# Cross attention with turned fp32 queries and keys in four row groups, and the mask addition and maximum in one instruction a head and tile

**Profile.** How to read it: one execution, slowest core, us unless ns; L and a number is a source line. 1 busy time by engine, 2 the same in 40 slices (tenths; PEclk the granted TensorE clock), 3 DMA queues, 4 the chain that set the end, 5 groups by cost and what they waited for, 6 DMA issues and landing times.

```text
span 960.2 us, 14343 instructions; the slowest of 8 cores (950.4 to 960.2 us)
## 1 busy us (share of the span) xinstructions
PE 711.9 (74%) x5288; PEld 390.1 (41%) x5288; DVE 692.1 (72%) x1381; ACT 546.3 (57%) x813; POOL 306.5 (32%) x301
## 2 busy tenths in 40 slices
PE   0376699999979975767876266646788678688877
PEld 0245333333323343645653124435233455355645
DVE  6868688888989558688875869756797665655452
ACT  4746268888758852746774236647366445244543
POOL 4846000000720307335752645446007323100000
PEclk9987589999979966678787557858598667666969
DMA  8100400000000040030010000220000510300000
GB/s 231 44 1 1 111 1 2 2 1 1 1 1 2 1 106 1 1 84 1 1 44 14 10 28 0 87 75 1 1 2 1 107 43 1 97 17 26 1 1 13
DMA packets 13927, 27.84 MB, mean 29 GB/s; under 512 B 834, under 2 KB 10018, under 8 KB 13602
## 3 DMA queue, kind: packets, MB, share of 16 engines
q1 hardware_dynamic: 13858, 26.93, 10.8%
HBM read 26.61 MB, written 0.32 MB: 28 GB/s over the span
## 4 chain that ended last, share of the span: by engine, by line
PE 42%; DVE 28%; ACT 7%; issue 5%; POOL 4%; DVEq 4%; POOLq 3%; ACTq 0%
PE ps L1212 7%; PE ps L1184 7%; DVE mx L1834 6%; PE ps L1160 5%; PE ps L1111 3%; PE ps L1119 3%; PE ps L1295 3%; DVE arena L1936 2%; DVE mx L1939 2%; PE ps L1173 2%; DVE q L1730 1%; PE ps L1309 1%; POOL xs L674 1%; PE ps L1528 1%; DVE arena L2098 1%
## 5 line engine op out<-in xcount | busy, mean ns | idle before, releaser
L1834 DVE TENSOR_REDUCE mx<-ps 128x1 f32<-128x1024 f32 x160 | 193.7, 1218 | 32.0 <-PE ps L1160 32.0
L908 ACT ACTIVATE work<-ps 128x512 f32<-128x512 f32 x320 | 186.0, 594 | 51.7 <-PE ps L1184 46.6
L1184 PE MATMUL ps<-arena 112*128 112x512 bf16 (+1 forms) x384 | 124.6, 360 | 3.2 <-ACT arena L926 2.2
L1212 PE MATMUL ps<-work,values 128*32 128x256 f32 (+2 forms) x1344 | 109.9, 399 | 0.8 <-ACT oT L934 0.5
L1160 PE MATMUL ps<-arena 112*128 112x512 bf16 x320 | 104.0, 413 | 7.6 <-DVE mx L1834 4.6
L1119 PE MATMUL ps<-ident,stk 128*112 128x128 bf16 x640 | 61.4, 274 | 40.1 <-DVE stk L1765 25.8
L1111 PE MATMUL ps<-weights,work 96*128 96x288 bf16 (+5 forms) x276 | 77.2, 446 | 17.3 <-DVE arena L2098 10.5
L1119 PEld LDWEIGHTS ps<-ident,stk 128*112 128x112 bf16 x640 | 56.5, 178 | 49.6 <-DVE stk L1765 32.4
L1184 PEld LDWEIGHTS ps<-arena 112*128 112x128 bf16 x384 | 35.3, 99 | 82.0 <-issue 38.2
L784 POOL TENSOR_TENSOR arena<-arena,mx 128x1232 f32<-128x1232 f32 x20 | 45.1, 2256 | 57.7 <-DVE mx L1939 57.3
L926 ACT ACTIVATE arena<-ps 2x512 bf16<-2x512 bf16 (+2 forms) x44 | 30.6, 695 | 56.6 <-PE ps L1173 56.6
(11 more groups left out here) (219 smaller groups left out, 1463.9 us busy)
## 6 DMA issues: line engine op xcount, KB each, us to landing
arena<-in_wrows_dram SPq DMA_DIRECT2D x5, 648.0 KB, 7.7
stk<-in_wrows_dram SPq DMA_DIRECT2D x5, 648.0 KB, 9.8
bias_row<-in_bias_dram SPq DMA_DIRECT2D x2, 1584.0 KB, 12.8
arena<-in_wctxT_dram SPq DMA_DIRECT2D x2, 1296.0 KB, 10.9
sw_row<-weight_scales_dram SPq DMA_DIRECT2D x2, 864.0 KB, 5.3
weights<-in_wfc_dram SPq DMA_DIRECT2D x4, 432.0 KB, 9.8
sw_row<-weight_scales_dram SPq DMA_DIRECT2D x2, 720.0 KB, 4.3
arena<-in_wkvT_dram SPq DMA_DIRECT2D x2, 648.0 KB, 6.0
```

The costliest lines, as they stand in the source:

```text
L908: act.activation(probs[0:kn, slot, half * 512:(half + 1) * 512], ps[0:kn, half, :], ACT.Exp).then_inc(at.exp_done, 1)
L1184: ins = pe.matmul(ps[0:kn, half, (q % 2) * SQ:(q % 2) * SQ + w], kk[0:SK, h, k0:k0 + kn], qstk[0:SK, h, q0:q0 + w], start=True, stop=True)
L1212: ins = pe.matmul(ps[32 * q:32 * q + VW, 6, o0:o0 + SQ], value_columns(vals, kn, kt, units[i].block(q)[0]), probs[0:kn, slot, q * SQ:(q + ...
L1834: dve.tensor_reduce(mx[:, j, i, 0:1], src, AX.X, ALU.max).then_inc(at.pass1_free, 1)
```

**Starting point.**

| what | value |
|---|---|
| time, median of 3 runs (lowest to highest) | 960.89 us (959.7 to 961.21) |
| the profiled execution's own time | 962.0 us |
| its span, slowest of 8 cores | 960.2 us (cores 950.4 to 960.2) |
| TensorE matmul busy | 711.9 us (74%) |
| VectorE busy | 692.1 us (72%) |
| ScalarE busy | 546.3 us (57%) |
| GpSimd busy | 306.5 us (32%) |
| chain that ended last | PE 42%, DVE 28%, ACT 7%, issue 5%, POOL 4% |

**Computes.**

```python
h = layer_norm(x, ln2_g, ln2_b, 1e-05)
q8, s, sm = quant_act(h)
q = quant_linear(q8, s, sm, wq2, bq2).reshape(b, n, H, D)   # acc * (s * sw) + b
k = (cond @ wk2.T + bk2).reshape(b, t, H, D)
v = (cond @ wv2.T + bv2).reshape(b, t, H, D)
logits = jnp.einsum('bqhd,bkhd->bhqk', q, k) / jnp.sqrt(D) + mask
p = jax.nn.softmax(logits, axis=-1)
a = jnp.einsum('bhqk,bkhd->bqhd', p, v)
```

**Modification.** Queries and keys of the cross attention are computed turned (head dimension in partitions): four heads of 18 rows stand at partitions 0, 32, 64 and 96 of one fp32 tile, each a product of 32 weight columns by up to 512 rows of activations. The scale of each row of x is spread over all partitions by a product of TensorE and a copy; VectorE multiplies by it, ScalarE applies the weight scale and the bias of the partition. A unit is now four heads by two tiles; its scores are eight fp32 products of 18 rows, from four row groups into four banks. Mask addition and maximum are one `tensor_tensor_reduce` for each head and tile. The probabilities are transposed and copied in four pieces through two banks, not in two through four. The bias and the weight scales in turned form are loaded by extra transfers.

```diff
+            def cross_keys_and_values():
+                for g in range(NB):
+                    for c in range(CT):
+                        for r in range(NB):
+                            o0 = (NB * g + r) * D
+                            pe.matmul(ps[32 * r:32 * r + VW, 4 + g // 2, 256 * (g % 2):256 * (g % 2) + S2], wkv[:, c, o0:o0 + VW],
+                                      ctxT_sb[:, c, :], start=(c == 0), stop=(c == CT - 1), skip_group_check=True)
...
+            def spread_token_scales(l, k):
...
+                for t in range(min(4, LAYER_TILES[l])):
+                    ins = pe.matmul(ps[:, 3, t * P:(t + 1) * P], sc[:, 4 * k + t:4 * k + t + 1].to_broadcast([P, P]), identf[:, :],
+                                    start=True, stop=True)
+                ins.then_inc(at_cross.scale_mm, 1)
+
+            def turned_queries(l, b):
+                g, half = q_blocks[l][b]
+                tiles = min(4, LAYER_TILES[l])
+                if b < 4:
+                    pe.wait_ge(at_cross.keys_ready, l + 1)
+                else:
+                    pe.wait_ge(at_cross.q_scaled, q_block_base[l] + b - 3)
+                for c in range(CT):
+                    k = KQ if c == CT - 1 else KC
+                    for r in range(NB):
+                        o0 = O_Q2 + (NB * g + r) * D
+                        ins = pe.matmul(ps[32 * r:32 * r + VW, 4 + b % 4, 0:tiles * P], w1T[0:k, c, o0:o0 + VW],
+                                        dims(q8T[0:k, c, 4 * half:4 * half + tiles], "p t n -> p (t n)"),
+                                        start=(c == 0), stop=(c == CT - 1), skip_group_check=True)
+                ins.then_inc(at_cross.q_mm, 1)
...
             # TensorE, cross_attend
-                def pass1(unit, n, step):
-                    pe.wait_ge(at.pass1_free, n * at.steps + step + 1)
-                    for k in range(2):
-                        h, t = unit.tile(2 * step + k)
-                        ins = pe.matmul(ps[:, 4 + step % 2, 256 * k:256 * k + S2], qstk[0:SK, h, t * P:(t + 1) * P],
-                                        kstk2[0:SK, h, 0:S2], start=True, stop=True)
+                def scores(unit, n):
+                    pe.wait_ge(at.pass1_free, n + 1)
+                    pe.wait_ge(at.q_ready, q_block_base[l] + q_blocks[l].index((unit.g, unit.pair // 2)) + 1)
+                    for a in range(QT):
+                        t = QT * unit.pair + a
+                        for r in range(NB):
+                            ins = pe.matmul(ps[:, r, 256 * a:256 * a + S2], qT[l][32 * r:32 * r + D, unit.g, t * P:(t + 1) * P],
+                                            kT[32 * r:32 * r + D, unit.g, :], start=True, stop=True)
                     ins.then_inc(at.pass1_ready, 1)
+                def turn_probs(slot, n, b):
+                    k0, kn = at.key_tiles[b // 2]
+                    if n * 4 + b >= 2:
+                        pe.wait_ge(at.probs_ready, n * 4 + b - 1)
+                    for i in range(4):
+                        ins = pe.transpose(ps[0:kn, 4 + b % 2, i * P:(i + 1) * P], masked[:, slot, 4 * (b % 2) + i, k0:k0 + kn], identf[:, :])
+                    ins.then_inc(at.et_ready, 1)
                 def step(s, unit, count, on):
-                    if on(-1):
-                        pass1(unit(-1), count(-1), 0)
-                        pass1(unit(-1), count(-1), 1)
                     if on(2):
                         pe.wait_ge(at.e_ready, count(2) + 1)
-                        for kt, (k0, kn) in enumerate(at.key_tiles):
-                            if on(3):
-                                pe.wait_ge(at.probs_ready, 2 * count(3) + kt + 1)
-                            for t in range(NT):
-                                ins = pe.transpose(ps[0:kn, 2 * kt + t // 4, (t % 4) * P:(t % 4 + 1) * P],
-                                                   masked[:, (s - 2) % 4, t, k0:k0 + kn], identf[:, :])
-                            ins.then_inc(at.et_ready, 1)
+                        turn_probs((s - 2) % 4, count(2), 0)
+                        turn_probs((s - 2) % 4, count(2), 1)
                     if on(-1):
-                        pass1(unit(-1), count(-1), 2)
-                        pass1(unit(-1), count(-1), 3)
+                        scores(unit(-1), count(-1))
+                    if on(2):
+                        turn_probs((s - 2) % 4, count(2), 2)
+                        turn_probs((s - 2) % 4, count(2), 3)
...
             # ScalarE
+                for b, (g, half) in enumerate(q_blocks[l]):
+                    w = min(4, nt) * P
+                    block_of = qT[l][:, g, half * 512:half * 512 + w]
+                    act.wait_ge(at_cross.q_scaled, q_block_base[l] + b + 1)
+                    act.activation(block_of, block_of, ACT.Identity, bias=turned_bias[:, l, g:g + 1],
+                                   scale=turned_sw[:, l, g:g + 1]).then_inc(at_cross.q_ready, 1)
                 def step(s, unit, count, on):
                     at = at_cross
-                    if on(3):
-                        j = (s - 3) % 2
-                        act.wait_ge(at.pv_done, count(3) + 1)
-                        for kt in range(2):
-                            act.wait_ge(at.et_ready, 2 * count(3) + kt + 1)
-                            act.activation(probs[0:MK, 2 * j + kt, :], dims(ps[0:MK, 2 * kt:2 * kt + 2, :], "p a n -> p (a n)"),
-                                           ACT.Copy).then_inc(at.probs_ready, 1)
                     if on(4):
...
                         act.activation(oT[:, 0:256], ps[:, 6, 0:256], ACT.Copy).then_inc(at.ot_ready, 1)
+                    if on(2):
+                        j = (s - 2) % 2
+                        act.wait_ge(at.pv_done, count(2) + 1)
+                        for b in range(4):
+                            act.wait_ge(at.et_ready, 4 * count(2) + b + 1)
+                            act.activation(probs[0:MK, 2 * j + b // 2, (b % 2) * 512:(b % 2 + 1) * 512], ps[0:MK, 4 + b % 2, :],
+                                           ACT.Copy).then_inc(at.probs_ready, 1)
...
             # VectorE, cross_attend: mask_scores
-                    for st in range(at.steps):
-                        two = dims(ps[:, 4 + st % 2, :], "p (k n) -> p k n", k=2)
-                        t = units[i].tile(2 * st)[1]
-                        dve.wait_ge(at.pass1_ready, n * at.steps + st + 1)
-                        dve.tensor_tensor(masked[:, slot, 2 * st:2 * st + 2, :], two[:, :, 0:S2],
-                                          mask_sb[:, t:t + 2, :], ALU.add).then_inc(at.pass1_free, 1)
-                    dve.drain()
-                    dve.tensor_reduce(mx4[:, slot], masked[:, slot], AX.X, ALU.max).then_inc(at.max_ready, 1)
+                    t = QT * units[i].pair
+                    dve.wait_ge(at.pass1_ready, n + 1)
+                    for q in range(NB):
+                        for a in range(QT):
+                            ins = dve.tensor_tensor_reduce(masked[:, slot, QT * q + a, :], ps[:, q, 256 * a:256 * a + S2], mask_sb[:, t + a, :],
+                                                           1.0, LOWEST, ALU.add, ALU.max, mx4[:, slot, QT * q + a:QT * q + a + 1])
+                    ins.then_inc(at.pass1_free, 1)
+                    dve.drain().then_inc(at.max_ready, 1)
...
             # VectorE, queries: in place of the scaling, the splits and the copies of stacks, tile by tile
+                for b, (g, half) in enumerate(q_blocks[l]):
+                    w = min(4, nt) * P
+                    dve.wait_ge(at_cross.scale_ready, 2 * l + half + 1)
+                    dve.wait_ge(at_cross.q_mm, q_block_base[l] + b + 1)
+                    dve.tensor_tensor(qT[l][:, g, half * 512:half * 512 + w], ps[:, 4 + b % 4, 0:w],
+                                      token_scale[:, half * 512:half * 512 + w], ALU.mult).then_inc(at_cross.q_scaled, 1)
```

More of the change, by code:

```diff
@@ L229, in __init__, with xattn_stack @@
                 self.inT_act = sem(f"{name}_inT_act")
-def xattn_stack(nc, x, ctxT, mask, wrows, wfc2, bias, lng, lnb, wkvT, bkv, w23T, wctxT, out, scratch):
+def xattn_stack(nc, x, ctxT, mask, wrows, wfc2, bias, tbias, lng, lnb, wkvT, bkv, w23T, wctxT, out, scratch):
     with ExitStack() as ctx:
@@ L476, in xattn_stack @@
         kv = {k: {n: sem(f"{k}_{n}") for n in ("kv_mm", "kv_x", "kv_hi", "kv_left", "kv_mid", "kv_stk", "kv_tr", "kv_done")}
-              for k in ("cross", "vip")}
-        st_qkv, st_q2 = Stage("qkv", sem, keys=True), Stage("q2", sem)
+              for k in ("vip",)}
+        st_qkv = Stage("qkv", sem, keys=True)
         st_q3, st_out = Stage("q3", sem, turned=True), Stage("out", sem, turned=True, stacked=False)
@@ L485, in xattn_stack @@
         vip_units = [Unit(u, False) for u in range(UNITS[1])]
+        cross_units = [[FourHeads(g, pair) for g in range(NB) for pair in range(t // QT)] for t in LAYER_TILES]
```

(53 more changed lines are left out.)

145 lines of the change are left out of this document (75 added, 70 removed).

**After the run.** Change in run time: -2.4%.

The changed kernel takes 938.0 us (median of 4 runs) against 960.74 us of the kernel before, run beside it: a ratio of 0.9758, 95% interval 0.9738 to 0.9777. It is faster by 2.4%, 22.7 us. One of the four runs, 948.82 us, had the cores of one die at a lower granted clock; such runs are left out of the ratios and of the times of the experiments, and without it the median here is 937.8 us. The profiled execution took 935.95 us by its own time.

A forecast was written before the change was run, and what follows sets the result against it. The prediction took VectorE and TensorE to share the limit where the change acts. From 960.9 us it took 27 off the path and added 1 for the score loop, giving 935 us, range 920 to 955.

The forecast's parts named there:

- The path: Cross queries up to the first score product: 19 us saved in layer 0, 8 in layer 1, 27 in all.
- The fused instruction: Score loop on VectorE: eight instructions, 318 ns plus 80 each, 3.2 us a unit against 3.3, so break-even.
- The turned score loop: Score loop in the new layout: same eight products and transposes on TensorE, about break-even, 1 us allowed as loss.
- the coupling that the prediction named: Score loop on ScalarE: exponentials follow the copies of the unit ahead more tightly; with slightly costlier copies, 1 us.
- The sum: Whole kernel: 960.9 - 27 + 1 = 935 us; faster by over 0.2% given 0.87.
- The predicted loop of +1 us: Score loop: expected to break even, with 1 us added for ScalarE's copies and the tighter exponentials.
- The rival: Score loop: fused instruction passes its columns twice, 716 ns, 48 us lost, 982 us; slower by over 0.2% given 0.10.

**Why the prediction was right in its sum, and wrong in two of its terms.**

The kernel became faster, from 960.7 to 938.0 us, mainly because the cross queries no longer pass through bf16 stacks. With the splits, the stack transposes and the copies of the queries left out of the old kernel, and nothing else changed in it but what the score products read and the waits that named the removed steps, it took 935.6 us against 961.6.

**The path: right.** The prediction took 27 us off the way to the first score product, 19 in layer 0 and 8 in layer 1. The traces show 20.7 and 6.8, together 27.5 us, of which the keys' products (8.7 us on the chain in layer 1) now hold a part. The assumption that products into four column groups hide in each other held: the 96 products of the queries, 432 ns each, were busy for 6.4 us in all.

**The fused instruction: mis-sized.** The prediction gave it 318 ns and 80 ns for handing out the maximum, 3.2 us a unit, the same as the four additions and the maximum before. One takes 314 ns, but they start 0.235 us apart and the read of the accumulator (84 ns) hides: 8 x 0.235 = 1.9 us, 1.4 less than 3.3. A duration is not an interval between starts. The old kernel's rows could have told it: two additions of 308 columns, 471 ns each, stood on the chain with 0.86 us together. Put into the old kernel alone, the fused instruction made it 13.9 us faster (947.65 against 961.56 us), since VectorE set its score loop, busy for 79 of 100 us.

**The turned score loop: mis-sized the other way.** The prediction allowed 1 us, on the ground that TensorE has the same eight products and the same transposes. The loops of the changed kernel are 8.7 us longer in layer 0 and 8.9 in layer 1 than those of the old layout with the same fused instruction (98.7 and 33.5 against 90.0 and 24.6 us). TensorE's own work on the products did not grow: 17.0 us busy in layer 0, against 19.4 for the bf16 stacks. One thing that changed is who waits for them: VectorE was idle for 17.1 us ahead of its instructions on their account, against 10.8 in the old layout with the fused instruction. The old loop had them in four pieces over two banks, between VectorE's pieces; the new one has them in one piece of 1.4 us at the 1.2 GHz clock, for which, in its first units, VectorE waits, and then VectorE's 1.9 us, for which TensorE waits. Another is the time that TensorE ran at 1.2 GHz, where it was busy without a gap from 405 to 430 us and a unit took 7.1 to 7.5 us, against 4.7 at 2.4 GHz. On cores with the same granted clock in layer 0's loop, 0.84, the changed kernel took 95.9 us for it and the old layout with the fused instruction 89.0, so 6 to 7 of the 8.7 us stand without a difference in clock. With the products in bf16, 5.6 us busy, the changed kernel took 925.0 us, 13 less; but layer 0's loop then ran at 1.2 GHz for 14 us in place of 38, and by the spread between cores I estimate that 7 us or more of the 12 us it lost come with that. With the banks released in halves it took 934.2. With the exponential ahead of the copies of the probabilities it took 933.9, so the coupling that the prediction named was 4 us and not 1. How the 17.6 us split among products, order and clock stays open. The Trainium skill, TensorEngine Tiling (Array Packing), section "PSUM Bottleneck", says that tiling speeds up TensorE and not the emptying of PSUM, which can become the limit; this case agrees in part: VectorE's 1.9 us a unit stands beside products of 0.35 us with bf16, and of 1.06 with fp32.

**The sum: right in part by luck.** Without the fused instruction the turned layout took 946 us, and with it 938. The predicted loop of +1 us was in truth 12.9 us gained (the old loops with the fused instruction take 114.6 us in all against 127.5) and 17.6 given back, measured +4.7. That two errors of this size nearly cancelled was luck; the path carried the prediction.

**The rival: did not happen.** It had the fused instruction pass its columns twice, 716 ns. The rows show 314.

**What to carry to other kernels.**

Size an instruction that is issued many times in a row by the distance between starts on the chain, not by its duration, and look in which stage its engine is the one that others wait for: the same 1.4 us a unit was worth 14 us in a loop that VectorE bounds, and about 8 in one where it takes turns with TensorE. Before two loops are compared, compare their granted clocks: the same loop took 95.9 us at 0.84 and 98.7 at 0.81, on two cores of one execution. Replacing a chain of small exchanges between engines by fewer, wider blocks pays nearly its whole length when the next stage cannot start before it ends. When one release covers all the banks of a stage, the producer's time can come onto the path even if its engine is no busier than before, as in the first units here, where 1.4 us of products and 1.9 us of VectorE followed one another; check also what stands between a unit's last copy and the next unit's first input on the in-order engine that does both.

**What the runs showed of the hardware.**

A VectorE instruction that started together with a GpSimd one took five times as long. The same clip of 96 x 576 elements (L2028), by the timeline of the kernel after:

```profile
461.21 0.46 DVE L2028 TENSOR_SCALAR int_mem<-stk 96x576 bf16<-96x576 f32 x1
...
461.93 2.24 POOL L817 TENSOR_TENSOR arena<-arena,mx 128x1232 f32<-128x1232 f32 x1 [0.18 <-issue]
...
468.08 2.24 POOL L817 TENSOR_TENSOR arena<-arena,mx 128x1232 f32<-128x1232 f32 x1 [3.91 <-DVEq L2008]
468.09 2.55 DVE L2028 TENSOR_SCALAR int_mem<-stk 96x576 bf16<-96x576 f32 x1
...
473.16 2.24 POOL L817 TENSOR_TENSOR arena<-arena,mx 128x1232 f32<-128x1232 f32 x1 [1.67 <-DVEq L2008]
473.17 2.55 DVE L2028 TENSOR_SCALAR int_mem<-stk 96x576 bf16<-96x576 f32 x1
```

At 461.21 it ended before GpSimd's subtraction began and took 0.46 us; at 468.09, 0.01 us behind it, it took 2.55, until 0.3 us after the subtraction ended, and again at 473.17. In the kernel before all six took 0.45 to 0.53 us; the three of them that overlapped a subtraction had begun 0.16 to 0.37 us ahead of it. Two of the long ones stand on the chain in layer 0 of the kernel after, 4.2 us longer together than before. What brings both together is that the fused code signals the maximum from a drain, at the very moment the clip is issued. With the fused instruction alone in the old kernel, two clips again took 2.55 us, at most 0.01 us behind a subtraction. With it undone in the changed kernel, where the maximum's own instruction signals, all six took 0.45 us; two had begun 0.16 us ahead of a subtraction, which then took 2.38 us in place of 2.24. The Trainium skill, SBUF — State Buffer, section "Who interferes with whom", states that VectorE in a two-port mode and GpSimd share a pair of ports that the first one holds for its whole instruction; these rows agree with it.

Fp32 products of 18 rows in four row groups cost 3.0 times the busy time of bf16 ones (17.0 against 5.6 us for 128 products, though at a mean clock of 0.81 against 0.92). Eight of them took 1.41 us at 1.2 GHz and 0.81 at 2.4 in fp32, and 0.44 and 0.32 us in bf16. The Trainium skill, FP8 and Floating Point Precision, section "TensorE Precision Notes", says that true fp32 takes four passes; the trace records two instructions for each product, 394 ns each, against one of 253 ns.
